# The first expert tile starts without the second tile's rows

**Profile.** How to read it: one execution, slowest core, us unless ns; L and a number is a source line. 1 busy time by engine, 2 the same in 40 slices (tenths; PEclk the granted TensorE clock), 3 DMA queues, 4 the chain that set the end, 5 groups by cost and what they waited for, 6 DMA issues and landing times.

```text
span 494.0 us, 11124 instructions
## 1 busy us (share of the span) xinstructions
PE 464.6 (94%) x3633; PEld 437.5 (89%) x3633; DVE 371.9 (75%) x644; ACT 321.4 (65%) x582; POOL 273.9 (55%) x246
## 2 busy tenths in 40 slices
PE   7699999999999999986999999999999999999991
PEld 7588899989898994976999999999999999999981
DVE  5968799999998773882787787887877777556670
ACT  1557788888888865011776666666666666679980
POOL 2308699999999800177235555555555544456222
PEclk9989999999999999998999999999999999999997
DMA  7406345463639009962112222212222222231100
GB/s 257 164 5 251 129 158 226 148 234 139 243 135 332 1 29 324 349 195 75 33 17 46 43 38 42 41 34 42 42 42 40 42 32 34 33 44 30 16 3 2
DMA packets 28402, 50.53 MB, mean 102 GB/s; under 512 B 3618, under 2 KB 23028, under 8 KB 26324
## 3 DMA queue, kind: packets, MB, share of 16 engines
q1 hardware_dynamic: 20884, 40.83, 23.5%
q0 software_dynamic: 7488, 9.32, 11.3%
HBM read 41.74 MB, written 9.31 MB: 103 GB/s over the span
## 4 chain that ended last, share of the span: by engine, by line
PE 49%; DMA 1%; DVE 1%; issue 1%; POOLq 0%; ACT 0%; POOL 0%; DVEq 0%; ACTq 0%
PE bank L1409 22%; PE bank L1371 18%; PE bank L1388 5%; PE bank L1354 2%; PE bank L1414 2%; DMA out<-y_sb,add_now 1%; DMA x_rows<-xn_dram,gather_now 1%; POOLq L65 0%; DVE h_lo L1127 0%; DVE w_lo L1102 0%; DVE w_lo L1082 0%; DVE h_hi L1125 0%; ACT w_hi L521 0%; POOL x_rows L470 0%; ACT y_sb L731 0%
## 5 line engine op out<-in xcount | busy, mean ns | idle before, releaser
L486 POOL DMA_INDIRECT out<-y_sb,add_now x39 | 71.2, 1827 | 108.9 <-ACT y_sb L731 89.4
L433 POOL TENSOR_TENSOR z<-z,relu_part 128x1024 f32<-128x1024 f32 x32 | 106.5, 3348 | 2.8 <-ACT relu_part L547 2.5
L721 ACT ACTIVATE h_full<-bank,b_cols 128x256 f32<-128x256 f32 (+1 forms) x184 | 69.5, 444 | 50.4 <-DVE h_lo L1127 48.2
L521 ACT ACTIVATE w_hi<-w_sb 128x1024 fp32r x76 | 78.1, 1058 | 15.4 <-PE bank L1371 13.7
L1409 PE MATMUL bank<-w_hi,h_hi 128*128 128x256 f32 x304 | 86.6, 285 | 0.9 <-DVE w_lo L1102 0.9
L1409 PE MATMUL bank<-w_lo,h_hi 128*128 128x256 f32 x304 | 86.0, 283 | 0.0
L1409 PE MATMUL bank<-w_hi,h_lo 128*128 128x256 f32 x304 | 85.9, 283 | 0.0
L1255 PE MATMUL bank<-v_hi,pt_hi 128*128 128x256 f32 x256 | 77.9, 304 | 4.5 <-DVE pt_lo L876 2.7
L1371 PE MATMUL bank<-xt_hi,w_hi 128*128 128x256 f32 x256 | 74.6, 291 | 0.0
L1371 PE MATMUL bank<-xt_hi,w_lo 128*128 128x256 f32 x256 | 73.1, 286 | 0.0
L1371 PE MATMUL bank<-xt_lo,w_hi 128*128 128x256 f32 x256 | 73.1, 285 | 0.0
(11 more groups left out here) (197 smaller groups left out, 1072.1 us busy)
## 6 DMA issues: line engine op xcount, KB each, us to landing
adj_sb<-adj SPq DMA_DIRECT2D x16, 1024.0 KB, 4.8
w_sb<-L_ffn_W SPq DMA_DIRECT2D x16, 512.0 KB, 5.6
w_sb<-L_ffn_W SPq DMA_DIRECT2D x8, 1024.0 KB, 11.9
x_sb<-x SPq DMA_DIRECT2D x4, 512.0 KB, 5.3
out<-x_sb SPq DMA_DIRECT2D x4, 512.0 KB, 6.5
xn_dram<-xn SPq DMA_DIRECT2D x4, 512.0 KB, 5.3
x_rows<-xn_dram,gather_now POOLq DMA_INDIRECT x39, 2.9
out<-y_sb,add_now POOLq DMA_INDIRECT x39, 3.9
```

The lines of the kernel that those rows point to most:

```text
L433: pool.tensor_tensor(z[:, par, cols], z[:, par, cols], relu_part[:, cols], ALU.add)\
L486: pool.indirect_dma_start(out=out, out_offset=bass.IndirectOffsetOnAxis(ap=add_now[:, par, h:h + 1], axis=0), in_=y_sb[:, par, h, :], in_o ...
L521: return act.activation(dst, src, ACT.Copy)
L721: act.activation(h_full[:, b % 2, i * n:(i + 1) * n], h_bank[k][:, i * n:(i + 1) * n], ACT.Relu, bias=b1_cols[:, bass.ds(e * FB + m * b + ...
```

**Timings so far.**

- time, median of 3: 494.41 us (493.51 to 495.2)
- span of the profiled execution: 494.0 us
- PE busy: 464.6 us (94%)
- VectorE (DVE) busy: 371.9 us (75%)
- ScalarE (ACT) busy: 321.4 us (65%)
- share of the chain that ended last, PE lines 1371, 1409: 18%, 22%

**Task.**

```python
x = x + gnn(layernorm(x), adj, ...)          # dense graph attention, 2048 tokens, 256 wide
x = x + ffn(layernorm(x)[None], ...)[0]      # mixture of 8 experts, top 2 of 8

# ffn, for tokens xf (2048 x 256), expert e
w = top2_weights(softmax(xf @ Wg + bg))
h = relu(xf @ W1[e] + b1[e])                 # 256 -> 1024
y = h @ W2[e] + b2[e]                        # 1024 -> 256
out = sum over e of w[:, e] * y[e]
```

**Change tried.** Three things move in step -1. TensorE transposes tile 1's rows inside tile 0's first layer, ahead of its fourth bank, where it did so ahead of the first. ScalarE and VectorE split tile 0's W2 (and select its bias) at the beginning of step -1, where they did so at the beginning of step 0. They split tile 1's rows between the third and the fourth hidden bank of tile 0, where they did so ahead of the first.

```diff
# scalar engine
@@ step
-                if not static or 0 <= t < TILES:
-                    if static and t == 0:
-                        act.wait_ge(w2_in, 16 * E)
+                if not static or 0 < t < TILES:
                     e = expert_of(t)
                     round_w2(t, 0, e)
                     round_w2(t, 1, e)
...
-                x_first = static and t == -1
+                x_late = static and t == -1
                 e_ahead = expert_of(t + 2) if split_w1 else None
-                if x_first:
-                    round_x(t + 2, par)
+                if x_late:
+                    act.wait_ge(w2_in, 16 * E)
+                    round_w2(0, 0, e_next)
+                    round_w2(0, 1, e_next)
                 if hidden:
                     bias_relu(t + 1, 0, e_next)
                 if split_w1:
...
                     bias_relu(t + 1, 1, e_next)
                 if split_w1:
                     round_w1(t + 2, 1, e_ahead)
-                if ahead and not x_first:
+                if ahead and not x_late:
                     round_x(t + 2, par)
                 if hidden and not half_tile(t + 1):
                     bias_relu(t + 1, 2, e_next)
+                    if x_late:
+                        round_x(t + 2, par)
                     bias_relu(t + 1, 3, e_next)
# vector engine
@@ step
-                if not static or 0 <= t < TILES:
+                if not static or 0 < t < TILES:
                     e = expert_of(t)
                     rest_w2(t, 0, e)
                     rest_w2(t, 1, e)
...
-                x_first = static and t == -1
+                x_late = static and t == -1
                 e_ahead = expert_of(t + 2) if split_w1 else None
-                if x_first:
-                    rest_x(t + 2, par)
+                if x_late:
+                    e = expert_of(0)
+                    rest_w2(0, 0, e)
+                    rest_w2(0, 1, e)
+                    select_bias(0)
                 if split_w1:
                     rest_w1(t + 2, 0, e_ahead)
                 if hidden:
                     split_hidden(t + 1, 0)
                 if split_w1:
                     rest_w1(t + 2, 1, e_ahead)
-                if ahead and not x_first:
+                if ahead and not x_late:
                     rest_x(t + 2, par)
                 if hidden:
                     split_hidden(t + 1, 1)
                 if hidden and not half_tile(t + 1):
                     split_hidden(t + 1, 2)
+                    if x_late:
+                        rest_x(t + 2, par)
                     split_hidden(t + 1, 3)
# tensor engine
@@ first_layer
                 for b in range(HBANKS):
+                    if isinstance(t, int) and t == 0 and b == HBANKS - 1:
+                        turn_x(1, 1, 0)
                     if b % 2 == 0:
@@ step
-                if not static or t + 2 < TILES:
+                if not static or (t + 2 < TILES and t != -1):
                     turn_x(t + 2, par, half + 1)
```

**Predicted.** TensorE was taken as the bound, with a chain through ScalarE and VectorE between tile 0's first and second layers. A second layer 3.2 us late plus 0.9 for the clock made 4.1 us: 498.5 us, range 496.5 to 499.9.

**Effect.** The edit cost 0.62% of the run time.

The changed kernel took 497.7 us (median of 6 runs, 496.22 to 499.45) beside 494.15 us before (6 runs, 493.51 to 495.2). The ratio is 1.0062, with a 95% interval of 1.0037 to 1.0086: slower, by about 0.6%. The profiled execution has a span of 495.4 us. In the changed kernel's rows line 1361 is the transposes of gathered rows, 1380 the first layer, 1418 the second; 1084 and 1104 are the remainders of W1 and W2, 1109 that of the rows, 1127 and 1129 the hidden split, 1202 a matmul on constants.

A forecast was written before the change was run, and what follows sets the result against it.

The forecast's parts named there:

- the main cause: Ahead of tile 1's first layer: its rows' remainder, made behind two hidden splits, moves the start from 238.2 to near 242.7 us.
- the sum: Second layer 3.2 us late plus 0.9 us for the lower clock: 4.1 us later in all.
- From the end of tile 0's first layer to the start of tile 1's: Rounding 1.07, remainder 1.22, hand-over 0.3, two splits of 1.1 and the rows' remainder 0.69: 5.5 us between these layers.
- The clock behind the wait: After TensorE idles some 4.9 us, a lower granted clock costs an estimated 1.3 us, of which 0.9 is counted.
- The end of tile 0's first layer: Layer starts about 1.5 us earlier, transposes take back 0.6; it ends near 237.2 us, not 238.05.
- strongest way to no change: Full clock in both gaps, delay 1.9 us, given back by VectorE's 2.4 us less W2 work: 494.4 us; chance within 0.3%: 0.07.
- W2 ahead: ScalarE, idle from 228.3 us, rounds W2 for nothing, and the wait for W2 goes.

**Why the prediction was right.**

The forecast was 498.5 us in a range of 496.5 to 499.9, slower with a chance of 0.90; the kernel took 497.7, slower than the 494.15 of before by 3.55 us. The direction and the main cause were right, and two terms of the sum were mis-sized in opposite directions.

**The main cause.** The change makes the remainder of tile 1's rows on VectorE behind the second half of W1's remainder and two hidden splits. That half of W1 can't be rounded until all four banks of tile 0's first layer are done, so the whole string runs while TensorE has nothing to do: it waits 4.9 us ahead of tile 1's first layer. When this order alone was put into the kernel before, the same wait of 4.9 us appeared and the kernel went from 494.0 to 499.85 us; when it alone was taken out of the changed kernel, by splitting those rows two hidden banks earlier, the wait fell to 0.5 us and the kernel took 491.45. In the changed kernel's trace the remainder of the rows starts at 238.69, right behind the split at 238.08, although its rounded part had been there since 236.5 (rounded from 235.90 for 0.59): VectorE's order held it, not its operand. The Trainium skill, "PSUM — Partial Sum Buffer", section "Engine vs sequencer instructions", has the queues of ScalarE and VectorE as strict FIFO. The trace agrees.

**From the end of tile 0's first layer to the start of tile 1's.** The forecast added one rounding, one remainder, two splits and the rows' remainder to 5.5 us. The trace has 5.3 (234.11 to 239.43). Right, and so is the wait of 4.9 us in it.

**The clock behind the wait.** The forecast held that an idle stretch of some 4.9 us would bring the granted clock down, and counted 0.9 us of a possible 1.3. The window behind the wait, from 240 to 245 us, has a granted clock of 0.72, and tile 1's first layer took 7.48 us. With the wait filled by 20 matmuls on constants the layer took 6.02 us at a granted clock of 1.00, and the whole kernel 495.49. So the fall of the clock cost 1.5 us (7.48 less 6.02), not 0.9; the estimate of 1.3, before a part of it was taken off, was nearer.

**The end of tile 0's first layer.** The forecast let it end 0.85 us earlier, by starting 1.45 earlier and carrying 0.6 of transposes, and its sum left the clock in that layer as low as before (granted 0.66 over 5 us); a full clock there stood only in what it named as the strongest way to no change. In the profile of the changed kernel the clock was 1.00 there, and the layer ended 8.56 us after the first transposes of tile 0's rows, where before it was 11.04: 2.5 us gained. This is the step that was mis-sized most, by 1.6 us. Of these, 1.2 are the clock (the layer's 48 matmuls took 6.02 us, before 7.22). The rest is the earlier start, which was 1.7 us, and the transposes, which took 0.44. For the start the forecast took 1.5 us, though its own times, the split of tile 0's rows done at 229.06 and the layer begun at 230.83, are 1.8 apart. The gain differs from execution to execution: with the same code up to that point and 40 matmuls put in behind it, the granted clock was 0.77 and 0.89 in the two windows from 225 to 235, and the layer ended 10.03 us after those transposes. The changed kernel's times spread over 3.2 us, and the mean granted clock of a whole execution goes with them: the three at 0.986 and 0.987 took 496.22 to 497.2 us, the traced one among them, and the three at 0.980 to 0.983 took 498.21 to 499.45. That it is the clock in tile 0's first layer that parts them is likely but not shown, as only one execution of each kernel has a trace. The Trainium skill, "TensorE: Matmul & The Clock Gate", section "What's actually happening", calls the slow stretch at the start of a kernel variable from run to run, with 6, 11 or 14 slow matmuls in one and the same kernel. The traces here show the like in the middle of a kernel.

**The sum.** 2.5 gained up to the end of tile 0's first layer, 5.5 lost from there to tile 0's second layer (12.80 us after, 7.28 before): 3.0 by the traces, 3.55 by the medians. The forecast had 0.85 gained and 4.95 lost, 4.1 in all. Both terms were too small and their errors partly cancel, so that it came within 0.8 us of the measured time is in part luck.

**W2 ahead.** The forecast held that ScalarE was idle ahead of tile 0's first hidden bank and would round W2 there at no cost. It did: W2 is rounded from 227.49, and the first hidden bank's ReLU follows at 229.48, when the bank's matmuls have just ended (229.34). ScalarE is idle again for 0.6 us before the next rounding, VectorE for 0.9 before the next remainder, and the second layer's wait of 0.9 us is gone. Together with the transposes in the midst it is worth 2.6 us where the rows are split in time (494.0 to 491.45). The two were not taken apart, nor from the place of the split, which is behind the first hidden bank there.

**The other side.** The forecast's strongest way to no change was a full clock in both gaps and VectorE's saved work given back later. The run with the wait filled by 20 matmuls shows the first half of it: at a granted clock of 1.00 in every window from 225 to 250 us, tile 0's second layer still started 1.6 us later than before, where 1.9 had been forecast. The second half found nothing to give back: from the start of that layer to the end all profiles have 248.0 to 248.7 us, and TensorE's only wait in that stretch is one of 1.0 us for the last weights' remainder, the same before and after. So work saved on VectorE had nothing to shorten.

**What to carry to other kernels.**

When an operand is asked for later, look at every queue that makes it: the place in the slowest engine's order decides, not the moment at which the first engine (here TensorE with its transposes) is free to do its part. A step that is put "between two others" may stand behind something that itself waits for the end of the stage it was meant to overlap; here that was half of W1, whose single buffer is free only after the last bank. And a wait of some microseconds on TensorE can have a second price, which is to be read from the granted clock of the window behind it: here 4.9 us of waiting lengthened the layer behind it by 1.5 us.

**What the runs showed of the hardware that was not expected.**

A matmul of two 32-bit float operands with 128 columns counts twice in the trace: 40 of them are 80 records, 0.11 us apart, and 9.10 us in the timeline (8.93 in the chain); 20 are 40 records and 4.63 us there. The transposes of 32-bit rows make one record each (4 for a tile). The rounded operands of the first layer make one record of 256 columns each 0.12 us (48 in 5.75 us). The granted clock in tile 0's first layer was 1.00 in two traces and below 0.9 in two others, with the same TensorE program up to that layer's end.
